# Gathering 127 of 128 partitions from GpSimd, and the last partition's rows from SyncE

## The chip, the cores and the metric

The kernel runs on one core of one Trainium2 chip. The metric is device time in microseconds (us). A core has TensorE (PE, with its weight loads shown apart as PEld), VectorE (DVE), ScalarE (ACT), GpSimd (POOL), SyncE (SP) and 16 DMA engines that all queues share.

## The reference

The operation is the front of a recommender: a small MLP on 13 dense features, 26 embedding lookups per sample, all pairwise dot products of the 27 vectors of a sample, and a projection of these. The batch B is 2048, each of the 26 tables has 6250 rows of D = 128 float32 (512 bytes a row), and the output is 2048 x 512.

```python
h = jax.nn.relu(dense @ W0 + b0)          # 13 -> 512
h = jax.nn.relu(h @ W1 + b1)              # 512 -> 256
b_mlp_out = h @ W2 + b2                   # 256 -> 128
emb = jax.vmap(lambda tbl, idx: tbl[idx])(emb_tables, emb_indices)
sparse = jnp.transpose(emb, (1, 0, 2))    # (2048, 26, 128)
T = jnp.concatenate([b_mlp_out[:, None, :], sparse], axis=1)
Z = jnp.einsum('bnd,bmd->bnm', T, T)
row, col = jnp.triu_indices(N, k=1)       # N = 27
Z_flat = Z[:, row, col]                   # 351 pairs
combined = jnp.concatenate([b_mlp_out, Z_flat], axis=1)
return combined @ Wp + bp                 # 479 -> 512
```

Indices at or above 6250 are clamped to the last row of their table.

## The kernel before

The batch is cut into 16 tiles of 128 samples, one sample on each SBUF partition. Two buffers, `rows[0]` and `rows[1]` (128 x 26 x 128), take the even and the odd tiles. TensorE, ScalarE, VectorE and SyncE each run a loop of 8 steps, with an even tile (s = 0) and an odd tile (s = 1) in each step; GpSimd's program is unrolled. Every engine's order is written out by hand and held together with semaphores.

- **GpSimd** issues 26 indirect DMAs for each tile (L194). One of them reads 128 indices from `row_idx`, one a partition, and fetches 128 table rows of 512 bytes into `rows[s]`. From the third tile on it first waits for `transposed` (L189), that is, until TensorE has read all of the tile two before.
- **TensorE** waits for the gathers of a group of 4 tables (L245), transposes them into PSUM (L249, 7 groups a tile, the last with 2 tables), VectorE and ScalarE copy alternate groups into `vecT` (L374, L327), and then come 128 small matmuls of each sample's vectors with themselves (gram, L258), the transposes of the pairs (L265) and the projection (L262, L270). In an even tile the MLP of both tiles (L220, L224, L229) lies between the transpose groups.
- **ScalarE** copies the projected tile to `out_sb[s]` (L341); then it copies the next step's `features` (L316).
- **SyncE** loads the index pieces and the 45 pieces of `Wp` and `bp` (L163 to L168) and then stores each tile (L174), waits for the store and gives `out_sb` free.

TensorE starts its loop when all `Wp` loads have landed (L234).

Of the kernel before, what the change touches and what calls it, by code (L numbers as in the profile page):

```python
# [19 lines left out]
def recommender_kernel(nc, dense, indices, w0, b0, w1, b1, w2, b2, tables, wp, bp, out):  # L20
    fp32 = mybir.dt.float32
    i32 = mybir.dt.int32
    ALU = mybir.AluOpType
    ACT = mybir.ActivationFunctionType

    P = 128
    Q = 32
    BATCH, FEATURES = dense.shape
    TABLES, VOCAB, D = tables.shape
    H0, H1, OUT = w0.shape[1], w1.shape[1], wp.shape[1]  # L30
    TILES = BATCH // P
    SLOTS = 2
    STEPS = TILES // SLOTS
# [7 lines left out]
    GROUPS = -(-TABLES // GROUP)  # L41
# [2 lines left out]
    assert GROUPS == MLP_MM  # L44
    MLP_EV = K0 + K1 + SLOTS
    MLP_LOADS = 5 + K1
    PIECES = [(0, 2), (2, 13), (13, TABLES)]

    idx_columns = indices.rearrange("n (p t) -> p n t", t=TILES)
    table_rows = tables.rearrange("t v d -> (t v) d")  # L50
    out_rows = out.rearrange("(p t) n -> t p n", t=TILES)

    def group_tables(k):
        return range(k * GROUP, min(TABLES, (k + 1) * GROUP))

    ctx = ExitStack()
    with ctx:  # L57
        def sb(name, shape, dt=fp32):
            return ctx.enter_context(nc.sbuf_tensor(name, shape, dt))
# [4 lines left out]
        def sem(name):  # L64
            return ctx.enter_context(nc.semaphore(name))

        def slot_sems(name):
            return [sem(f"{name}{s}") for s in range(SLOTS)]
# [3 lines left out]
        clamped = sb("clamped", [P, TABLES, TILES])  # L72
        table_i = sb("table_i", [P, TABLES], i32)
        table = sb("table", [P, TABLES])
        table_plus = sb("table_plus", [P, TABLES, TILES])
        row_idx = sb("row_idx", [P, TABLES, TILES], i32)
        dense_sb = sb("dense_sb", [P, TILES, FEATURES])
        denseT = sb("denseT", [FEATURES + 1, TILES * P])
        features = sb("features", [FEATURES + 1, SLOTS * P])
# [34 lines left out]
        idx_clamped = sem("idx_clamped")  # L114
        idx_wrapped = sem("idx_wrapped")
        idx_ready = sem("idx_ready")
        denseT_done = sem("denseT_done")
        denseT_copied = sem("denseT_copied")

# [14 lines left out]
        pairs_copied = sem("pairs_copied")  # L134
        projected = sem("projected")
        out_copied = sem("out_copied")
        out_sb_free = sem("out_sb_free")
        stored = slot_sems("stored")

        def wp_loads():  # L140
# [18 lines left out]
        @block.sync  # L159
        def _(sp):  # L160
            for k in (0, 2):
                first, last = PIECES[k]
                sp.dma_start(raw_idx[:, first:last, :], idx_columns[:, first:last, :]).then_inc(idx_loaded[k], 16)  # L163
            sp.dma_start(wp_mlp[:, :], wp[0:D, :]).then_inc(wp_loaded, 16)
            sp.dma_start(wp_pair[PAIRS:PAIRS + 1, CHUNKS - 1, :], bp.rearrange("(a n) -> a n", a=1))\
                .then_inc(wp_loaded, 16)
            for chunk, part, step, count, first in WP_LOADS:
                sp.dma_start(wp_pair[part:part + step * (count - 1) + 1:step, chunk, :],  # L168
                             wp[first:first + count, :]).then_inc(wp_loaded, 16)

            with sp.Fori(0, STEPS) as i:
                for s in range(SLOTS):
                    sp.wait_ge(out_copied, SLOTS * i + s + 2)
                    sp.dma_start(out_rows[bass.ds(SLOTS * i + s, 1), :, :].rearrange("a p n -> (a p) n"),  # L174
                                 out_sb[s][:, :]).then_inc(stored[s], 16)
                    sp.wait_ge(stored[s], 16 * (i + 1))
                    sp.sem_inc(out_sb_free, 1)

        @block.gpsimd
        def _(pool):  # L180
            pool.memset(ident[:, :], 0.0).then_inc(ident_zeroed, 1)
            pool.iota(table_i[:, :], [[1, TABLES]], base=0, channel_multiplier=0).then_inc(table_i_ready, 1)
            pool.wait_ge(ident_zeroed, 1)
            pool.affine_select(out=ident[:, :], in_=ident[:, :], compare_op=ALU.not_equal, fill=1.0, base=0,
                               pattern=[[-1, P]], channel_multiplier=1).then_inc(ident_ready, 1)
            for t in range(TILES):
                s = t % SLOTS
                if t >= SLOTS:
                    pool.wait_ge(transposed, GROUPS * (t - SLOTS + 1))  # L189
                for n in range(TABLES):  # L190
                    for k, (first, last) in enumerate(PIECES):
                        if t == 0 and n == first:
                            pool.wait_ge(idx_ready, k + 1)
                    pool.indirect_dma_start(  # L194
                        out=rows[s][:, n, :], out_offset=None, in_=table_rows,
                        in_offset=bass.IndirectOffsetOnAxis(ap=row_idx[:, n, t:t + 1], axis=0),
                    ).then_inc(gathered[s][n // GROUP], 16)

        @block.tensor
        def _(pe):  # L200
# [31 lines left out]
            with pe.Fori(0, STEPS) as i:  # L232

                pe.wait_ge(wp_loaded, 16 * (2 + len(WP_LOADS)))  # L234
                pe.wait_ge(ones_ready, 2)
                pe.wait_ge(gram_zeroed, 1)
                for s in range(SLOTS):
                    for k in range(GROUPS):
                        g = GROUPS * s + k
                        if s == 0:  # L240
                            mlp_block(i, k)
                        if k == GROUPS - 1:

                            pe.wait_ge((copied_dve, copied_act)[(g - 1) % 2], GROUPS * i + (g - 1) // 2 + 2)
                        pe.wait_ge(gathered[s][k], 16 * len(group_tables(k)) * (i + 1))  # L245

                        pe.wait_ge((copied_dve, copied_act)[g % 2], GROUPS * i + g // 2 + 1)
                        for n in group_tables(k):
                            mm = pe.transpose(trans_ps[g % 2][:, n % GROUP, :], rows[s][:, n, :], ident[:, :])  # L249
                        mm.then_inc(transposed, 1)  # L250


                    pe.wait_ge(mlp_copied, MLP_EV * i + K0 + K1 + s + 2)
                    pe.wait_ge((copied_dve, copied_act)[g % 2], GROUPS * i + g // 2 + 2)
                    for g in range(Q):
                        for j in range(P // Q):
                            v = vecT[s][:, Q * j + g, :]
                            mm = pe.matmul(gram_ps[Q * j:Q * j + N, g // 16, (g % 16) * N:(g % 16 + 1) * N],  # L258
                                           v, v, start=True, stop=True)
                    mm.then_inc(gram_done, 1)  # L260
                    pe.wait_ge(out_copied, SLOTS * i + s + 1)
                    pe.matmul(out_ps[:, :], vecT[s][:, :, 0], wp_mlp[:, :], start=True, stop=False)  # L262
                    pe.wait_ge(packed, SLOTS * i + s + 1)
                    for c in range(CHUNKS):
                        mm = pe.transpose(pair_ps[0:PAIRS, c, :], pairs[:, c, :], ident[:, :])  # L265
                    mm.then_inc(pairs_done, 1)
                    pe.wait_ge(pairs_copied, SLOTS * i + s + 2)
                    for c in range(CHUNKS):
                        k = PAIRS + (c == CHUNKS - 1)
                        mm = pe.matmul(out_ps[:, :], pairT[0:k, c, :], wp_pair[0:k, c, :],  # L270
                                       start=False, stop=(c == CHUNKS - 1))
                    mm.then_inc(projected, 1)

        @block.scalar
        def _(act):
# [11 lines left out]

            for first in (mlp_copied, copied_act, out_copied):
                act.sem_inc(first, 1)
            act.sem_inc(out_sb_free, SLOTS)  # L290

            act.wait_ge(ones_ready, 1)
            for h in range(TILES // 4):
# [20 lines left out]
            with act.Fori(0, STEPS) as i:  # L314
# [3 lines left out]
                for s in range(SLOTS):  # L318
# [18 lines left out]
                    act.activation(pairs[:, :, :].rearrange("p c (r k) -> p (c r) k", k=HALF), src, ACT.Copy)\  # L337
                        .then_inc(packed, 1)
                    act.wait_ge(projected, SLOTS * i + s + 1)
                    act.wait_ge(out_sb_free, SLOTS * i + s + 1)  # L340
                    act.activation(out_sb[s][:, :], out_ps[:, :], ACT.Copy).then_inc(out_copied, 1)  # L341

        @block.vector
        def _(dve):
            for first in (copied_dve, turned, pairs_copied):
                dve.sem_inc(first, 1)
            dve.wait_ge(table_i_ready, 1)
            dve.tensor_copy(table[:, :], table_i[:, :]).then_inc(table_ready, 1)
# [2 lines left out]
            for k, (first, last) in enumerate(PIECES):  # L351
# [8 lines left out]
                dve.wait_ge(idx_wrapped, k + 1)  # L360
                dve.scalar_tensor_tensor(out=row_idx[:, first:last, :], in0=plus, scalar=float(VOCAB), in1=x,
                                         op0=ALU.mult, op1=ALU.add).then_inc(idx_ready, 1)
            dve.memset(denseT[:, :], 1.0).then_inc(ones_ready, 1)
            dve.memset(pairT[:, :, :], 1.0).then_inc(ones_ready, 1)
            dve.memset(gram_ps[:, :, :], 0.0).then_inc(gram_zeroed, 1)
            with dve.Fori(0, STEPS) as i:
                for s in range(SLOTS):
                    for k in range(GROUPS):
                        g = GROUPS * s + k
                        if g % 2 == 0:  # L370
# [3 lines left out]
                            dve.tensor_copy(vecT[s][:, :, 1 + GROUP * k:1 + GROUP * k + m].rearrange("d b n -> d n b"),  # L374
                                            trans_ps[0][:, 0:m, :]).then_inc(copied_dve, 1)

                    dve.wait_ge(gram_done, SLOTS * i + s + 1)
                    src = bass.AP(tensor=gram_ps[:, :, :].tensor, offset=gram_ps[:, :, :].offset,
                                  ap=[list(gram_ps[:, :, :].ap[0]), [1, N], [512, 2], [N, 16]])
# [30 lines left out]
```

## Time and profile before

| | before |
|---|---|
| median of 3 runs | 544.38 us (543.7 to 544.45) |
| the profiled execution's own time | 543.29 us |
| its span | 541.5 us |
| POOL busy | 393.6 us (73%), 416 gathers |
| PE busy | 340.8 us (63%) |
| ACT busy | 120.2 us (22%) |
| DVE busy | 93.4 us (17%) |
| 16 DMA engines, gather queue | 34.4% |

The span is what the profiler saw from the first to the last instruction; the execution took 1.8 us more. Busy shares are means over the whole span, so they say which engine has room and not yet which one sets the time: that is read from the chain and the waits.

### The profile page before, as it was taken

How to read it: one execution, taken by the hardware profiler on the slowest of the kernel's cores; microseconds unless marked ns; L12 is line 12 of the kernel's file. 1: busy time of each engine (PE TensorE's matmuls, PEld its weight loads, DVE VectorE, ACT ScalarE, POOL GpSimd, SP SyncE). 2: the span in 40 equal slices, each digit the busy share in tenths (PEclk: the TensorE clock that was granted, in tenths of full speed). 3: DMA queues.
4: the chain of work that ended last, by engine and by line, in shares of the span. 5: the costliest groups of instructions: out<-in, count | busy, mean ns of one | idle time of the engine just before them, and what ended most of it. 6: DMA issues, size and time to landing. Idle time of an engine off the chain costs nothing.

```text
span 541.5 us, 11395 instructions
## 1 busy us (share of the span) xinstructions
PE 340.8 (63%) x4944; PEld 213.5 (39%) x4944; DVE 93.4 (17%) x101; ACT 120.2 (22%) x181; POOL 393.6 (73%) x423
## 2 busy tenths in 40 slices
PE   4096557642798427974479735897269852797426
PEld 2073344421455214642336423364144721455223
DVE  4021212121112111121012111121121121112111
ACT  2032213120132211322113121232112320132211
POOL 6777777777777777777777777777777777777740
PEclk9558768995658856596565965578565885659857
DMA  7433434333343333434334343333434333343320
GB/s 167 64 55 53 73 57 72 52 72 54 51 72 54 71 53 53 71 53 71 53 62 65 50 73 53 71 54 55 70 52 73 52 72 55 50 71 53 72 39 19
DMA packets 21253, 33.59 MB, mean 62 GB/s; under 512 B 11150, under 2 KB 12046, under 8 KB 21244
## 3 DMA queue, kind: packets, MB, share of 16 engines
q0 software_dynamic: 13312, 27.29, 34.4%
q1 hardware_dynamic: 5104, 5.30, 3.0%
q10 hardware_dynamic: 2828, 0.88, 0.7%
q8 instruction: 5, 0.08, 0.1%
q14 instruction: 4, 0.03, 0.0%
HBM read 29.25 MB, written 4.19 MB: 62 GB/s over the span
## 4 chain that ended last, share of the span: by engine, by line
POOL 71%; issue 23%; PE 2%; DMA 1%; DVE 1%; ACT 0%; POOLq 0%; SPq 0%
POOL rows L194 71%; PE out_ps L270 1%; DMA raw_idx<-in_r_emb_indices_dram 1%; DMA rows<-in_L_rec_emb_tables_dram,row_idx 1%; PE gram_ps L258 1%; PE trans_ps L249 0%; POOLq L57 0%; DVE vecT L374 0%; DVE prod L380 0%; ACT pairs L337 0%; ACT vecT L327 0%; PE pair_ps L265 0%; ACT out_sb L341 0%; DVE pairT L382 0%; SPq L163 0%
## 5 line engine op out<-in xcount | busy, mean ns | idle before, releaser
L194 POOL DMA_INDIRECT rows<-in_L_rec_emb_tables_dram,row_idx x416 | 392.8, 944 | 128.7 <-issue 126.2
L249 PE MATMUL trans_ps<-ident,rows 128*128 128x128 f32 x416 | 96.0, 374 | 114.2 <-DMA rows<-in_L_rec_emb_tables_dram,row_idx 96.6
L249 PEld LDWEIGHTS trans_ps<-ident,rows 128*128 128x128 f32 x416 | 65.2, 189 | 160.1 <-issue 99.7
L374 DVE COPY vecT<-trans_ps 128x512 f32<-128x512 f32 (+1 forms) x56 | 61.3, 1094 | 320.5 <-PE trans_ps L249 320.5
L327 ACT ACTIVATE vecT<-trans_ps 128x512 f32<-128x512 f32 (+1 forms) x56 | 61.9, 1105 | 133.0 <-PE trans_ps L249 133.0
L270 PE MATMUL out_ps<-wp_pair,pairT 117*128 117x512 f32 (+1 forms) x96 | 71.5, 904 | 10.4 <-DVE pairT L382 10.4
L258 PE MATMUL gram_ps<-vecT 128*27 128x27 f32 x4096 | 57.7, 210 | 20.4 <-ACT vecT L327 6.8
L258 PEld LDWEIGHTS gram_ps<-vecT 128*27 128x27 f32 x4096 | 50.9, 122 | 30.5 <-issue 20.9
L220 PE MATMUL mlp_ps<-features,w_sb 14*128 14x256 f32 x64 | 36.8, 674 | 22.1 <-DMA wp_pair<-in_L_rec_Wp_dram 15.2
L224 PE MATMUL mlp_ps<-h,w_sb 128*128 128x256 f32 x128 | 46.1, 524 | 0.0
L270 PEld LDWEIGHTS out_ps<-wp_pair,pairT 117*128 117x128 f32 (+1 forms) x96 | 24.3, 269 | 39.7 <-issue 26.1
L224 PEld LDWEIGHTS mlp_ps<-h,w_sb 128*128 128x128 f32 x128 | 34.5, 285 | 6.0
L380 DVE STREAM_TRANSPOSE prod<-gram_ps 128x864 f32<-128x864 f32 x16 | 17.3, 1083 | 85.3 <-PE gram_ps L258 85.3
L220 PEld LDWEIGHTS mlp_ps<-features,w_sb 14*128 14x128 f32 x64 | 15.1, 292 | 40.1 <-issue 22.6
L341 ACT ACTIVATE out_sb<-out_ps 128x512 f32<-128x512 f32 x16 | 9.6, 597 | 93.2 <-PE out_ps L270 93.2
L330 ACT ACTIVATE prod<-prod 128x169 f32<-128x169 f32 x16 | 5.5, 344 | 96.0 <-DVE prod L380 96.0
L265 PE MATMUL pair_ps<-ident,pairs 128*117 128x128 f32 x48 | 9.8, 314 | 24.1 <-ACT pairs L337 24.1
L305 ACT ACTIVATE h<-mlp_ps 128x256 f32<-128x256 f32 x32 | 12.4, 386 | 50.5 <-PE mlp_ps L220 50.5
L265 PEld LDWEIGHTS pair_ps<-ident,pairs 128*117 128x117 f32 x48 | 6.5, 187 | 36.7 <-ACT pairs L337 36.7
L262 PE MATMUL out_ps<-wp_mlp,vecT 128*128 128x512 f32 x32 | 20.9, 735 | 0.0
L308 ACT ACTIVATE h<-mlp_ps,b_sb 128x256 f32<-128x256 f32 x16 | 7.6, 474 | 36.9 <-PE mlp_ps L224 36.9
L382 DVE COPY pairT<-pair_ps 117x384 f32<-117x384 f32 x16 | 8.9, 558 | 30.5 <-PE pair_ps L265 30.5
(24 smaller groups left out, 64.2 us busy)
## 6 DMA issues: line engine op xcount, KB each, us to landing
rows<-in_L_rec_emb_tables_dram,row_idx POOLq DMA_INDIRECT x416, 3.4
out_dram<-out_sb SPq DMA_DIRECT2D x16, 256.0 KB, 2.5
w_sb<-in_L_rec_W_dram ACTq DMA_DIRECT2D x1, 512.0 KB
wp_pair<-in_L_rec_Wp_dram SPq DMA_DIRECT2D x14, 26.0 KB
wp_mlp<-in_L_rec_Wp_dram SPq DMA_DIRECT2D x1, 256.0 KB
w_sb<-in_L_rec_W_dram ACTq DMA_DIRECT2D x1, 128.0 KB
wp_pair<-in_L_rec_Wp_dram SPq DMA_DIRECT2D x6, 18.0 KB
raw_idx<-in_r_emb_indices_dram SPq DMA_DIRECT2D x1, 104.0 KB, 3.7
```

Source lines behind the costliest of these rows:

```text
L194: pool.indirect_dma_start(out=rows[s][:, n, :], out_offset=None, in_=table_rows, in_offset=bass.IndirectOffsetOnAxis(ap=row_idx[:, n, t:t ...
L220: mm = pe.matmul(dst, w0_sb[:, c * P:(c + 1) * P], features[:, :], start=True, stop=True)
L224: mm = pe.matmul(dst, w1_sb[:, k, (c - K0) * P:(c - K0 + 1) * P], h0[:, k, :], start=(k == 0), stop=(k == K0 - 1))
L249: mm = pe.transpose(trans_ps[g % 2][:, n % GROUP, :], rows[s][:, n, :], ident[:, :])
L258: mm = pe.matmul(gram_ps[Q * j:Q * j + N, g // 16, (g % 16) * N:(g % 16 + 1) * N], v, v, start=True, stop=True)
L262: pe.matmul(out_ps[:, :], vecT[s][:, :, 0], wp_mlp[:, :], start=True, stop=False)
L265: mm = pe.transpose(pair_ps[0:PAIRS, c, :], pairs[:, c, :], ident[:, :])
L270: mm = pe.matmul(out_ps[:, :], pairT[0:k, c, :], wp_pair[0:k, c, :], start=False, stop=(c == CHUNKS - 1))
L305: act.activation(h0[:, c, :], src, ACT.Relu).then_inc(mlp_copied, 1)
L327: act.activation(vecT[s][:, :, 1 + GROUP * k:1 + GROUP * k + m].rearrange("d b n -> d n b"), trans_ps[1][:, 0:m, :], ACT.Copy).then_inc(co ...
L374: dve.tensor_copy(vecT[s][:, :, 1 + GROUP * k:1 + GROUP * k + m].rearrange("d b n -> d n b"), trans_ps[0][:, 0:m, :]).then_inc(copied_dve, 1)
L380: dve.transpose(prod[:, 0:N, :], src).then_inc(turned, 1)
```

## The change

GpSimd's gathers take partitions 0 to 126 only. Partition 127 of every tile and table is now fetched by SyncE with one plain DMA a row (26 a tile, 416 in all), at a byte offset that it loads into a register from a small table `edge_start`. VectorE computes that table once at the start with four operations on partition 0, from indices that SyncE loads into `edge_raw`. The stores of the output move from SyncE to ScalarE. TensorE's first group of each tile waits for all 26 rows of partition 127 (`edge_gathered`), and SyncE waits, ahead of a tile's rows, until the buffer has been transposed (`edge_free`, which VectorE raises).

```diff
+    BULK = P - 1
+    ROW_BYTES = 4 * D
...
         @block.sync
...
+            sp.dma_start(edge_raw[:, :, :], idx_columns[BULK:P, :, :]).then_inc(edge_loaded, 16)
...
             with sp.Fori(0, STEPS) as i:
+                sp.wait_ge(edge_step, 4)
                 for s in range(SLOTS):
-                    sp.wait_ge(out_copied, SLOTS * i + s + 2)
-                    sp.dma_start(out_rows[bass.ds(SLOTS * i + s, 1), :, :].rearrange("a p n -> (a p) n"),
-                                 out_sb[s][:, :]).then_inc(stored[s], 16)
-                    sp.wait_ge(stored[s], 16 * (i + 1))
-                    sp.sem_inc(out_sb_free, 1)
+
+                    sp.wait_ge(edge_free[s], i + 1)
+                    _, starts = nc.values_load_multi_w_load_instructions(
+                        edge_start[:, bass.ds(SLOTS * i + s, 1), 0:TABLES].rearrange("a b n -> a (b n)"),
+                        engines=[mybir.EngineType.SP], min_val=0, max_val=(TABLES * VOCAB - 1) * ROW_BYTES,
+                        skip_runtime_bounds_check_because="clamped to its table's rows by VectorE")
+                    for n, start in enumerate(starts):
+                        sp.dma_start(rows[s][BULK:P, n, :].bitcast(u8),
+                                     table_bytes[:, bass.ds(start, ROW_BYTES)]).then_inc(edge_gathered[s], 16)
...
                     pool.indirect_dma_start(
-                        out=rows[s][:, n, :], out_offset=None, in_=table_rows,
-                        in_offset=bass.IndirectOffsetOnAxis(ap=row_idx[:, n, t:t + 1], axis=0),
+                        out=rows[s][0:BULK, n, :], out_offset=None, in_=table_rows,
+                        in_offset=bass.IndirectOffsetOnAxis(ap=row_idx[0:BULK, n, t:t + 1], axis=0),
                     ).then_inc(gathered[s][n // GROUP], 16)
...
                         pe.wait_ge(gathered[s][k], 16 * len(group_tables(k)) * (i + 1))
+                        if k == 0:
+                            pe.wait_ge(edge_gathered[s], 16 * TABLES * (i + 1))
...
                     act.wait_ge(projected, SLOTS * i + s + 1)
-                    act.wait_ge(out_sb_free, SLOTS * i + s + 1)
+                    act.wait_ge(stored[s], 16 * (i + 1))
                     act.activation(out_sb[s][:, :], out_ps[:, :], ACT.Copy).then_inc(out_copied, 1)
+                    act.wait_ge(out_copied, SLOTS * i + s + 2)
+                    act.dma_start(out_rows[bass.ds(SLOTS * i + s, 1), :, :].rearrange("a p n -> (a p) n"),
+                                  out_sb[s][:, :]).then_inc(stored[s], 16)
...
+                    dve.wait_ge(transposed, SLOTS * GROUPS * i + GROUPS * (s + 1))
+                    dve.sem_inc(edge_free[s], 1)
                     dve.wait_ge(gram_done, SLOTS * i + s + 1)
```

SyncE's loop, in the program order of its queue, stood like this before (the last row of the `Wp` loads, then the body of the loop with its two stores; ISA and REGISTER_ALU rows are waits and register work):

```order
L168 DMA wp_pair<-in_L_rec_Wp_dram 1x512
L171 UNCONDITIONAL_BRANCH
L171 ISA
L174 ISA
L174 DMA out_dram<-out_sb 128x512
L176 ISA
L173 REGISTER_ALU
L174 ISA
L174 DMA out_dram<-out_sb 128x512
```

In the changed kernel the same place reads:

```order
L181 DMA wp_pair<-in_L_rec_Wp_dram 1x512
L184 UNCONDITIONAL_BRANCH
L188 REGISTER_ALU
L189 ISA
L189 TENSOR_LOAD edge_start
L194 DMA rows<-in_L_rec_emb_tables_dram 1x512 x26
L189 ISA
L189 TENSOR_LOAD edge_start
L194 DMA rows<-in_L_rec_emb_tables_dram 1x512 x26
```

The first tile's 26 rows stand behind all loads of `Wp`, and each tile has one register load and 26 DMAs in place of a store.

ScalarE's queue at the end of an even tile and the start of the odd one stood like this before:

```order
L337 ACTIVATE pairs<-prod 128x351
L341 ACTIVATE out_sb<-out_ps 128x512
L325 REGISTER_ALU
L327 ACTIVATE vecT<-trans_ps 128x4x128
```

In the changed kernel the store has come between the copy of the output and the next tile's first copy:

```order
L358 ACTIVATE pairs<-prod 128x351
L361 ISA
L362 ACTIVATE out_sb<-out_ps 128x512
L364 ISA
L364 DMA out_dram<-out_sb 128x512
L346 REGISTER_ALU
L348 ACTIVATE vecT<-trans_ps 128x4x128
```

## Rows read from the trace of the kernel before

**Rows 1.** The page, part 1: busy time, share and instructions of each engine

```profile
span 541.5 us, 11395 instructions
PE 340.8 (63%) x4944; PEld 213.5 (39%) x4944; DVE 93.4 (17%) x101; ACT 120.2 (22%) x181; POOL 393.6 (73%) x423
```

**Rows 2.** The chain that ended last: shares of the span by engine

```profile
POOL 71%; issue 23%; PE 2%; DMA 1%; DVE 1%; ACT 0%; POOLq 0%; SPq 0%
```

**Rows 3.** Line 194 alone: durations in ns, idle before, landing

```profile
L194 POOL DMA_INDIRECT rows<-in_L_rec_emb_tables_dram,row_idx x416: 940/944/1097, 3.6 to 521.9; - x139
  issue: 126.2, 414
DMA to landing us min/median/max: 2.4/3.4/4.1
```

**Rows 4.** Timeline, first and last gather and last copy: start, duration (us)

```profile
3.60 1.10 POOL L194 DMA_INDIRECT rows<-in_L_rec_emb_tables_dram,row_idx  x1 [2.19 <-DVE row_idx L361]
...
521.89 0.94 POOL L194 DMA_INDIRECT rows<-in_L_rec_emb_tables_dram,row_idx  x1 [0.30 <-issue]
...
538.22 0.60 ACT L341 ACTIVATE out_sb<-out_ps 128x512 f32<-128x512 f32 x1 [5.87 <-PE out_ps L270]
```

**Rows 5.** The waits: who waited for whom, us in total, times, longest

```profile
PE trans_ps L249 <- DMA rows<-in_L_rec_emb_tables_dram,row_idx: 96.6, 29, 4.7
```

**Rows 6.** DMA queues: packets, MB, share of 16 engines' span

```profile
q0 software_dynamic: 13312, 27.29, 34.4%
q1 hardware_dynamic: 5104, 5.30, 3.0%
```

**Rows 7.** Timeline of SyncE's queue: issues of loads of `Wp`

```profile
4.13 0.37 SPq L168 DMA_DIRECT2D wp_pair<-in_L_rec_Wp_dram  x1
...
12.50 0.25 SPq L168 DMA_DIRECT2D wp_pair<-in_L_rec_Wp_dram  x1
...
13.53 0.79 SPq L168 DMA_DIRECT2D wp_pair<-in_L_rec_Wp_dram  x1
...
24.31 0.42 SPq L168 DMA_DIRECT2D wp_pair<-in_L_rec_Wp_dram  x1
```

**Rows 8.** Line 174, the stores: issue durations in ns, landing in us

```profile
L174 SPq DMA_DIRECT2D out_dram<-out_sb x16: 332/332/409, 61.1 to 539.0; - x16
DMA to landing us min/median/max: 2.0/2.5/3.6
```

**Rows 9.** Timeline of TensorE and ScalarE around an even tile and its neighbours

```profile
395.52 0.66 PE L249 MATMUL trans_ps<-ident,rows 128*128 128x128 f32 x2 [1.34 <-DVE vecT L374]
...
411.05 0.40 ACT L316 ACTIVATE features<-denseT 14x256 f32 x1
411.50 1.22 PE L220 MATMUL mlp_ps<-features,w_sb 14*128 14x256 f32 x2 [0.98 <-ACT features L316]
...
441.77 1.14 PE L249 MATMUL trans_ps<-ident,rows 128*128 128x128 f32 x8
```

**Rows 10.** Timeline of TensorE in the first two tiles

```profile
25.99 1.21 PE L220 MATMUL mlp_ps<-features,w_sb 14*128 14x256 f32 x2 [15.23 <-DMA wp_pair<-in_L_rec_Wp_dram]
...
27.13 1.11 PE L249 MATMUL trans_ps<-ident,rows 128*128 128x128 f32 x4
...
42.84 0.41 PE L249 MATMUL trans_ps<-ident,rows 128*128 128x128 f32 x2 [0.20 <-ACT vecT L327]
...
60.12 1.04 PE L249 MATMUL trans_ps<-ident,rows 128*128 128x128 f32 x8
...
62.14 1.06 PE L249 MATMUL trans_ps<-ident,rows 128*128 128x128 f32 x8 [0.98 <-ACT vecT L327]
```

**Rows 11.** Timeline of VectorE ahead of its loop

```profile
4.95 0.27 DVE L354 TENSOR_SCALAR clamped<-raw_idx 128x208 f32<-128x208 int32 x1 [0.31 <-DMA raw_idx<-in_r_emb_indices_dram]
5.25 0.38 DVE L357 SCALAR_TENSOR_TENSOR table_plus<-clamped,table 128x208 f32<-128x208 f32 x1
...
6.40 1.76 DVE L363 MEMSET denseT<- 14x2048 f32 x1 [0.36 <-issue]
```

More of the change, by code:

```diff
@@ L22, in recommender_kernel @@
     i32 = mybir.dt.int32
+    u8 = mybir.dt.uint8
     ALU = mybir.AluOpType
@@ L51, in recommender_kernel @@
     out_rows = out.rearrange("(p t) n -> t p n", t=TILES)
+    table_bytes = tables.rearrange("t v d -> (t v d)").rearrange("(a n) -> a n", a=1).bitcast(u8)
     def group_tables(k):
@@ L76, in recommender_kernel @@
         row_idx = sb("row_idx", [P, TABLES, TILES], i32)
+        edge_raw = sb("edge_raw", [1, TABLES, TILES], i32)
+        edge_clamped = sb("edge_clamped", [1, TABLES, TILES])
+        edge_table = sb("edge_table", [1, TABLES, TILES])
+        edge_start = sb("edge_start", [1, TILES, 32], i32)
         dense_sb = sb("dense_sb", [P, TILES, FEATURES])
@@ L116, in recommender_kernel @@
         idx_ready = sem("idx_ready")
+        edge_loaded = sem("edge_loaded")
+        edge_step = sem("edge_step")
+        edge_gathered = slot_sems("edge_gathered")
+        edge_free = slot_sems("edge_free")
         denseT_done = sem("denseT_done")
@@ L136, in recommender_kernel @@
         out_copied = sem("out_copied")
-        out_sb_free = sem("out_sb_free")
         stored = slot_sems("stored")
@@ L289, in _ @@
                 act.sem_inc(first, 1)
-            act.sem_inc(out_sb_free, SLOTS)
+            for s in range(SLOTS):
+                act.sem_inc(stored[s], 16)
             act.wait_ge(ones_ready, 1)
@@ L339, in _ @@
                     act.wait_ge(projected, SLOTS * i + s + 1)
-                    act.wait_ge(out_sb_free, SLOTS * i + s + 1)
+                    act.wait_ge(stored[s], 16 * (i + 1))
                     act.activation(out_sb[s][:, :], out_ps[:, :], ACT.Copy).then_inc(out_copied, 1)
+                    act.wait_ge(out_copied, SLOTS * i + s + 2)
+                    act.dma_start(out_rows[bass.ds(SLOTS * i + s, 1), :, :].rearrange("a p n -> (a p) n"),
+                                  out_sb[s][:, :]).then_inc(stored[s], 16)
+            for s in range(SLOTS):
+                act.wait_ge(stored[s], 16 * (STEPS + 1))
         @block.vector
         def _(dve):
-            for first in (copied_dve, turned, pairs_copied):
+            for first in (copied_dve, turned, pairs_copied, *edge_free):
                 dve.sem_inc(first, 1)
@@ L362, in _ @@
                                          op0=ALU.mult, op1=ALU.add).then_inc(idx_ready, 1)
+            dve.wait_ge(edge_loaded, 16)
+            dve.tensor_scalar(edge_clamped[:, :, :], edge_raw[:, :, :], float(VOCAB - 1), float(-VOCAB), ALU.min, ALU.max)\
+                .then_inc(edge_step, 1)
+            dve.wait_ge(edge_step, 1)
+            dve.scalar_tensor_tensor(out=edge_table[:, :, :], in0=edge_clamped[:, :, :], scalar=0.0,
+                                     in1=table[0:1, :].unsqueeze(2).to_broadcast([1, TABLES, TILES]),
+                                     op0=ALU.is_lt, op1=ALU.add).then_inc(edge_step, 1)
+            dve.wait_ge(edge_step, 2)
+            dve.scalar_tensor_tensor(out=edge_table[:, :, :], in0=edge_table[:, :, :], scalar=float(VOCAB),
+                                     in1=edge_clamped[:, :, :], op0=ALU.mult, op1=ALU.add).then_inc(edge_step, 1)
+            dve.wait_ge(edge_step, 3)
+            dve.tensor_scalar(edge_start[:, :, 0:TABLES].rearrange("a t n -> a n t"), edge_table[:, :, :],
+                              float(ROW_BYTES), None, ALU.mult).then_inc(edge_step, 1)
             dve.memset(denseT[:, :], 1.0).then_inc(ones_ready, 1)
```

## The prediction

> **What bounds the kernel now.** I read the page's busy times first, then the chain that ended last, then the line of the gathers, then the waits. POOL is the busiest engine with 393.6 of 541.5 us [rows 1], but 73% alone does not make it the bound. The chain does: 71% of the span is POOL and 23% is "issue" [rows 2], and line 194 shows what that issue is. There are 416 gathers of 944 ns each, and 126.2 us of idle time in 414 gaps, 0.30 us a gap, in which POOL waits for nothing that the profile shows [rows 3]. So the gathers run at a fixed pace: first start 3.60, last start 521.89 [rows 4], 518.29 / 415 = 1.249 us from one to the next, and 32.5 us a tile of 26. Neither of GpSimd's waits on `transposed` shows. TensorE on its side waited 96.6 us for gathers that had not landed [rows 5]. The reader is to see that the time is 3.6 us of start, 415 periods of 1.249 us, and 19.6 us from the last gather's start to the end of the span (541.5 - 521.89); the profiled execution's own time, 543.29 us, is 1.8 us more, and it stands 1.1 us (0.2%) under the median of the runs, 544.38.
>
> **How far the bound can move.** TensorE is next. An even tile, with the MLP, goes from 411.50 to 441.77, 30.3 us with next to no waiting for gathers [rows 9]. An odd tile that need not wait for them would do four groups of transposes in the time from 60.12 to 62.14, twice over: two groups take 2.0 us [rows 10] (the row of 8 at 60.12 is two groups), so the last of seven starts some 7 us in, and from an odd tile's last transposes to the next step's first matmul it is 411.50 - 395.52 = 16.0 us [rows 9]. That makes 23.0 us, and a pair of tiles 53.3 us against the 65.0 us that GpSimd needs. TensorE takes over at 53.3 / 52 = 1.025 us a gather.
>
> **The gathers with 127 partitions.** The trace holds no gather with another number of rows, so this price is bounded from two sides. What a gather of 128 is made of can be read: 13312 packets / 416 = 32 packets of 27.29 MB / 13312 = 2050 bytes, that is four rows each, two packets on each of the 16 engines [rows 6]. 128 divides evenly over 16 engines; 127 is prime, so either one engine gets a row less, or all 127 rows go to a single engine. In the first case generation falls by 1/128 of 0.944 us at most, 7 ns a gather and 3 us in all. In the second GpSimd may be spared the work for 15 further engines. The nearest rows for that are SyncE's issues of `Wp` pieces: 13 rows took 0.37 us and the one-row piece 0.25 us [rows 7] (the row at 4.13 is one of 14 pieces of 13 rows, that at 12.50 the piece of one row), 10 ns for each further row with its engine. The same generator needs only 332 ns for a store of 128 rows [rows 8], so rows as such cost it little. Taking 10 ns for each of 15 engines gives 0.15 us a gather and a period of 1.10 us; that is the value I take. GpSimd does this work in software and may need more for each engine, so the far end is the one where TensorE takes over; the near end is no saving at all.
>
> If one engine takes the whole gather, it also lands later. 34.4% of 16 x 541.5 us over 13312 packets is 224 ns a packet of four rows [rows 6], 56 ns a row; 127 rows in turn on one engine are 7.1 us, against two packets or 0.45 us now: up to 6.7 us more. In the middle of the kernel this is hidden: GpSimd looks for `transposed` of a tile only after another tile's gathers, some 29 us at the new period. Were that cover gone, every tile would pay it. It is paid once, behind the last gather. Throughput holds if consecutive gathers take different engines: 7.1 us of work every 16 x 1.10 us.
>
> [...]
>
> **SyncE's rows.** 416 single-row DMAs: the cheapest one-row issue took 0.25 us, the dearest 0.42 [rows 7], plus 0.04 us between two. 26 of them are 7.5 to 12 us. The register load of 26 offsets has no row; from nothing to the whole room left in a tile (below) is its bound, and I take a few us. With landing at 2.5 us [rows 8] a tile needs 10 to 20 us. SyncE may start when the same slot's tile before is transposed, and TensorE wants the rows about one tile period plus four gathers later, 33 us or more. Hidden, with over 10 us to spare. If it were not, each us would be paid sixteen times.
>
> **The start.** SyncE's last `Wp` load starts at 24.31 [rows 7] and ends at 24.7; the load of `edge_raw` adds 0.4 us. Then the first tile's rows: 25.1 + load + 7.5 to 12 + 2.5 = 36 to 43 us. TensorE's first transposes move from 27.13 to about 38, 11 us later; the seven groups with the MLP take 42.84 - 27.13 = 15.7 us [rows 10], and so `transposed` is complete at 54 us. GpSimd wants it after 52 gathers, at 3.6 + 52 x 1.10 = 61 us: just hidden, and comfortably so at 1.249 (68.5 us). VectorE's four new operations, of 0.27 to 0.38 us like those before them [rows 11] and up to twice that as they have 416 elements, put off its memsets by 1 to 3 us, which ends long before TensorE's loop.
>
> **ScalarE's stores.** Each adds an issue of 0.33 to 0.41 us [rows 8] and a short wait for its own copy, about 0.6 us. Behind it stand the next tile's copy and, after an odd tile, the `features` at 411.05, for which TensorE waited 0.98 us [rows 9]: 0.6 us on TensorE's chain, which has 11.7 us of room a pair at the old period and 3.9 at 1.10. Free unless TensorE is the bound; then 16 x 0.6, or about 10 us at most. SyncE's old wait for a store, 2.5 us, blocked nobody, and so nothing is won there.
>
> **The sum.** 3.6 + 415 x 1.10 + 19.6 + 6.7 + 1.8 = 488.2 us. I forecast 488. The other end of this case is TensorE's chain: 38 + 8 x 53.3 + 3.3 (from the last copy, 538.22, to 541.5 [rows 4]) + 1.8 = 469.5, and up to 479 with the stores on it; it is reached from a period of 1.056 us down.
>
> **The rivals.**
> 1. **The gather stays as dear and lands later** (slower). GpSimd still writes 127 pairs of descriptors and perhaps something for all 16 engines, so the period stays 1.249 - 0.007 us, and the last gather lands 6.7 us later: 543.3 - 3 + 6.7 = 547, or 550 with no saving of a row. This decides when the period falls by less than 6.7 / 415 = 16 ns. For it speaks that the gather's 944 ns have never varied with anything but the first two [rows 3], so nothing shows a part that belongs to the engines; against it, 10 ns an engine in the only rows that vary their number [rows 7]. [...]
> 2. **The split stays over 16 engines, nothing changes**: 543.3 - 3 to 543.3, a period shorter by 0 to 7 ns and no late landing. For it: the two packets an engine [rows 6] could simply be one row short.
> 3. **GpSimd's generation takes a slower path for a count that is not a multiple of 16**: if a row that is now worth 944 / 128 = 7.4 ns cost 10, the gather is 1.27 us, the period 1.57 and the time 680. No row speaks for it beyond the regular pace of 128.
> 4. **SyncE becomes the bound**: it would need over 32.5 / 26 = 1.25 us a row, register load included. The dearest issue of any `Wp` piece is 0.79 us [rows 7], one with spread partitions. At 1.5 us a row the time would be 16 x 39 + 40 = 664.
> 5. **TensorE is the bound** (period under 1.056): 468 to 479, part of my own case.
>
> **How the numbers follow.** The gather gets cheaper by more than 16 ns, forecast and rival 5 together: 0.62, own range 466 to 537. Rival 1: 0.18. Rival 2: 0.10, half of it within 0.2% (the least that a measurement of this kernel tells from no change), half a gain of some 0.4%. Rival 3: 0.06. Rival 4: 0.04. Faster 0.66, same 0.05, slower 0.29. The range 466 to 552 takes in the forecast, rivals 1, 2 and 5, and leaves out rivals 3 and 4; some of the first case can fall outside its own range.
>
> **What would show it.** The duration of one gather: about 0.79 us with the gap still at 0.30 (forecast), 0.94 (rivals 1 and 2), over 0.95 (rival 3). Gather landing: 3.4 us as now means 16 engines, about 10 means one. TensorE's first transposes near 38 us. The waits: if GpSimd now waits for transposes, TensorE is the bound; if TensorE waits for single rows in every tile, SyncE is. I am wrong if the number of rows or engines has no part in GpSimd's 944 ns, or if SyncE's register load is over 10 us.

## The result and the profile after

The changed kernel takes 1212.9 us against 544.0: a ratio of 2.233, 95% interval 2.229 to 2.237. The forecast was 488 us with a range of 466 to 552 and a chance of 0.66 for faster, so it missed in size and in sign.

The page of the changed kernel, parts 1 and 3 (columns as in [rows 1] and [rows 6]):

```profile
span 1209.6 us, 12280 instructions
PE 367.5 (30%) x4944; PEld 228.0 (19%) x4944; DVE 96.9 (8%) x105; ACT 122.3 (10%) x181; POOL 1061.0 (88%) x423
...
q0 software_dynamic: 113152, 30.25, 14.8%
```

The chain that ended last, as in [rows 2]:

```profile
POOL 86%; issue 11%; DMA 2%; PE 1%; DVE 0%; POOLq 0%; ACT 0%; DVEq 0%
```

The gathers' line in the changed kernel, the counterpart of [rows 3]:

```profile
L212 POOL DMA_INDIRECT rows<-in_L_rec_emb_tables_dram,row_idx x416: 2544/2548/2707, 3.9 to 1188.1; - x139
  issue: 125.9, 413
  PE trans_ps L269: 0.6, 2
DMA to landing us min/median/max: 6.6/7.0/8.6
```

The time lies in one row. A gather of 127 rows lasts 2.548 us, where one of 128 lasted 0.944; the gap of 0.30 us between two is what it was. The period is (1188.1 - 3.9) / 415 = 2.853 us, and 3.9 us of start, 415 periods of 2.853 (1184.2) and 21.5 from the last gather's start to the end make 1209.6 us. GpSimd was the bound and still is, and 415 x (2.853 - 1.249) = 666 us of the 668 that the span grew by are in its 415 periods. TensorE now waits 706.3 us for gathers, against 96.6 [rows 5]:

```profile
PE trans_ps L269 <- DMA rows<-in_L_rec_emb_tables_dram,row_idx: 706.3, 87, 11.5
```

The queue's packets say what a gather of 127 holds that one of 128 does not: 113152 / 416 = 272 packets against 32 [rows 6], and 30.25 MB / 416 = 72.7 KB, though 127 rows are 65.0 KB. A gather of 128 rows moved 27.29 MB / 416 = 65.60 KB [rows 6] for rows of 65,536 bytes, about 64 bytes more. I take these for 16 increments of its semaphore, 4 bytes each, and allow the same here. What is left of the 7.7 KB, some 7.6 KB in 240 packets, equals 15 x 127 entries of 4 bytes (7620 bytes), eight to a packet: 15 x 16 = 240 packets. So bytes and packets both fit one engine with all the rows and an entry of 4 bytes for each row on each of the 15 others.

SyncE's new work, its register load and its row DMAs (durations in ns: least, median and most):

```profile
L189 SPq TENSOR_LOAD <-edge_start x16: 3011/3240/3534, 27.7 to 1047.7; - x16
...
L194 SPq DMA_DIRECT2D rows<-in_L_rec_emb_tables_dram x416: 224/225/1412, 30.9 to 1060.1; - x139
```

### The profile page after: what moved, and what is told of

Read it like the earlier page. It is cut to its first block, busy times and chain, and to the rows that moved or that the text cites. A ratio compares the mean times of both kernels' runs of the same rounds, so it can differ in the third digit from the quotient of the medians.

```text
span 1209.6 us, 12280 instructions
## 1 busy us (share of the span) xinstructions
PE 367.5 (30%) x4944; PEld 228.0 (19%) x4944; DVE 96.9 (8%) x105; ACT 122.3 (10%) x181; POOL 1061.0 (88%) x423
## 3 DMA queue, kind: packets, MB, share of 16 engines
q0 software_dynamic: 113152, 30.25, 14.8%
q1 hardware_dynamic: 3671, 1.32, 0.8%
## 4 chain that ended last, share of the span: by engine, by line
POOL 86%; issue 11%; DMA 2%; PE 1%; DVE 0%; POOLq 0%; ACT 0%; DVEq 0%
POOL rows L212 86%; DMA rows<-in_L_rec_emb_tables_dram,row_idx 2%; PE trans_ps L269 0%; PE gram_ps L278 0%; PE out_ps L290 0%; POOLq L62 0%; DMA raw_idx<-in_r_emb_indices_dram 0%; DVE vecT L413 0%; DVE prod L421 0%; ACT pairs L358 0%; ACT vecT L348 0%; PE pair_ps L285 0%; ACT out_sb L362 0%; DVE pairT L423 0%; ACT prod L351 0%
## 5 line engine op out<-in xcount | busy, mean ns | idle before, releaser
L212 POOL DMA_INDIRECT rows<-in_L_rec_emb_tables_dram,row_idx x416 | 1060.2, 2548 | 129.1 <-issue 125.9
L269 PE MATMUL trans_ps<-ident,rows 128*128 128x128 f32 x416 | 112.1, 417 | 756.3 <-DMA rows<-in_L_rec_emb_tables_dram,row_idx 706.3
L269 PEld LDWEIGHTS trans_ps<-ident,rows 128*128 128x128 f32 x416 | 70.8, 208 | 815.7 <-DMA rows<-in_L_rec_emb_tables_dram,row_idx 458.2
L290 PE MATMUL out_ps<-wp_pair,pairT 117*128 117x512 f32 (+1 forms) x96 | 61.3, 789 | 10.4 <-DVE pairT L423 10.4
L278 PE MATMUL gram_ps<-vecT 128*27 128x27 f32 x4096 | 54.5, 226 | 18.3 <-ACT vecT L348 6.9
L242 PE MATMUL mlp_ps<-h,w_sb 128*128 128x256 f32 x128 | 55.0, 608 | 0.0
L242 PEld LDWEIGHTS mlp_ps<-h,w_sb 128*128 128x128 f32 x128 | 40.2, 329 | 8.4
L282 PE MATMUL out_ps<-wp_mlp,vecT 128*128 128x512 f32 x32 | 25.6, 892 | 0.0
L247 PE MATMUL mlp_ps<-h,w_sb 128*128 128x256 f32 x32 | 15.3, 634 | 0.0
```

The lines of the kernel that those rows point to most:

```text
L212: pool.indirect_dma_start(out=rows[s][0:BULK, n, :], out_offset=None, in_=table_rows, in_offset=bass.IndirectOffsetOnAxis(ap=row_idx[0:BUL ...
L242: mm = pe.matmul(dst, w1_sb[:, k, (c - K0) * P:(c - K0 + 1) * P], h0[:, k, :], start=(k == 0), stop=(k == K0 - 1))
L247: mm = pe.matmul(dst, w2_sb[:, k, :], h1[:, k, :], start=(k == 0), stop=(k == K1 - 1))
```

## The experiments

The theory after reading this: the cost lies in the gather of 127 rows itself, because 127 has no divisor from 2 to 16 and one engine gets all its rows. The rivals: SyncE's 416 DMAs, ScalarE's stores or the new waits slow GpSimd; or any count but a multiple of 16 is dear; or each missing row costs.

**Only the gather.** The kernel before, with 127 partitions from the third tile on. It leaves partition 127 with old rows, and its outputs with them.

```diff
-                        out=rows[s][:, n, :], out_offset=None, in_=table_rows,
-                        in_offset=bass.IndirectOffsetOnAxis(ap=row_idx[:, n, t:t + 1], axis=0),
+                        out=rows[s][0:last, n, :], out_offset=None, in_=table_rows,
+                        in_offset=bass.IndirectOffsetOnAxis(ap=row_idx[0:last, n, t:t + 1], axis=0),
```

with `last = P if t < SLOTS else P - 1`.

> The kernel before, with only one thing changed: from the third tile on GpSimd gathers partitions 0 to 126; partition 127 keeps the rows of the slot's first tile, so its outputs are not the reference's. If the gather of 127 rows is itself what became dear (my theory), a gather lasts 2.55 us, the period is 2.85, and the time is 3.6 + 52 x 1.25 + 364 x 2.85 + 22 = about 1128 us. The rival, that SyncE's single-row DMAs or ScalarE's stores slow GpSimd down, expects gathers of 0.94 us and about 544 us.

Measured: 1125.0 us, ratio 2.072 (2.066 to 2.077). The line of the gathers in this kernel:

```profile
L195 POOL DMA_INDIRECT rows<-in_L_rec_emb_tables_dram,row_idx x416: 940/2540/2552, 3.7 to 1101.8; - x139
DMA to landing us min/median/max: 2.5/6.6/7.9
```

With none of SyncE's rows in the program the gather is as long, 2.540 us against 2.548. The forecast of 1128 came out within 3 us.

**Everything but the gather.** The changed kernel with 128 partitions again; SyncE's rows go to a tile that nobody reads.

```diff
-                        out=rows[s][0:BULK, n, :], out_offset=None, in_=table_rows,
+                        out=rows[s][:, n, :], out_offset=None, in_=table_rows,
...
-                        sp.dma_start(rows[s][BULK:P, n, :].bitcast(u8),
+                        sp.dma_start(edge_rows[s][:, n, :].bitcast(u8),
```

> The changed kernel with gathers of all 128 partitions again; SyncE's 416 rows go to a tile of their own that nothing reads, with all the waits kept. If the gather is the cause, this runs as the kernel before: 544 us, within 0.5% (a start of TensorE 16 us later, hidden before GpSimd's third tile; 0.3 us for the store at the end). The rival, that the single rows, the stores or the waits cost the time, expects 1150 us or more.

Measured: 542.4 us, ratio 0.9994 (0.9978 to 1.001): no change. The start is late as the prediction had it, and hidden. TensorE's first transposes, the last of the first tile, and the gathers' line in this kernel:

```profile
38.33 1.11 PE L270 MATMUL trans_ps<-ident,rows 128*128 128x128 f32 x4 [10.13 <-DMA edge_rows<-in_L_rec_emb_tables_dram]
...
53.44 0.41 PE L270 MATMUL trans_ps<-ident,rows 128*128 128x128 f32 x2 [0.20 <-ACT vecT L349]
```

```profile
L213 POOL DMA_INDIRECT rows<-in_L_rec_emb_tables_dram,row_idx x416: 940/944/1320, 3.6 to 522.2; - x139
```

These two runs settle where the time went. The 364 gathers of 127 rows in the first cost 1125.0 - 543.4 = 581.6 us, 1.60 us each, which is the difference of the periods; 52 more at this price make 1208 us, against 1212.9 in the changed kernel. All the rest of the change costs nothing that can be measured.

**The sweep over counts.** One kernel, one profile, another count in each tile. It leaves rows out, so only its gathers are of interest, and it ran once. The 26 gathers of a tile agree within 0.03 us (the very first, 1.14 us, aside).

```diff
+    SPAN = [(0, c) for c in (128, 128, 127, 126, 124, 120, 112, 96, 80, 64, 48, 32, 16, 8, 4, 2)]
```

> The kernel before, with another number of gathered partitions in each tile: 128, 128, 127, 126, 124, 120, 112, 96, 80, 64, 48, 32, 16, 8, 4, 2; the others keep earlier rows, so most outputs are not the reference's. Only the gather's duration and its packets in each tile are of interest. Theory A (what matters is whether the count is a multiple of 16): 112, 96, 80, 64, 48, 32 and 16 fall evenly from 0.94 us and have 32 packets or fewer, while 127, 126, 124 and 120 all stand near 2.5 us with some 272 packets. Theory B (what matters is the largest divisor up to 16): 127 stands at 2.55, 126 (14) and 120 (15) are cheap, 124 (4) lies between. Theory C (each missing row costs): cost grows from 127 down to 120.

One gather each from the tiles with 128, 127, 126, 124, 120, 112 and 64 rows (start, duration in us):

```profile
60.14 0.94 POOL L196 DMA_INDIRECT rows<-in_L_rec_emb_tables_dram,row_idx  x1 [0.30 <-issue]
...
100.21 2.55 POOL L196 DMA_INDIRECT rows<-in_L_rec_emb_tables_dram,row_idx  x1 [0.30 <-issue]
...
149.32 0.98 POOL L196 DMA_INDIRECT rows<-in_L_rec_emb_tables_dram,row_idx  x1 [0.30 <-issue]
...
200.05 1.28 POOL L196 DMA_INDIRECT rows<-in_L_rec_emb_tables_dram,row_idx  x1 [0.30 <-issue]
...
230.34 0.98 POOL L196 DMA_INDIRECT rows<-in_L_rec_emb_tables_dram,row_idx  x1 [0.30 <-issue]
...
260.73 0.92 POOL L196 DMA_INDIRECT rows<-in_L_rec_emb_tables_dram,row_idx  x1 [0.30 <-issue]
...
350.55 0.90 POOL L196 DMA_INDIRECT rows<-in_L_rec_emb_tables_dram,row_idx  x1 [0.30 <-issue]
```

Theory A falls: 126 and 120 are no multiples of 16 and cost 0.98. Theory C falls: 126 is far cheaper than 127. Theory B stands, with the divisor in this way: take the largest divisor of the count up to 16 as the number of engines and look at the rows that each gets. The profile does not tell which engines a gather uses; here and below their number is the theory's, and the times and packets are what it is measured by.

| rows | engines by theory B | rows each | mean us |
|---|---|---|---|
| 128 | 16 | 8 | 0.941 |
| 127 | 1 | 127 | 2.542 |
| 126 | 14 | 9 | 0.978 |
| 124 | 4 | 31 | 1.282 |
| 120 | 15 | 8 | 0.980 |
| 112 | 16 | 7 | 0.925 |
| 64 | 16 | 4 | 0.900 |
| 16 | 16 | 1 | 0.838 |

The counts left out of the table, 96, 80, 48 and 32 on 16 engines, fall evenly from 0.912 to 0.864 us, and 8, 4 and 2 rows, one on each of as many engines, take 0.851, 0.874 and 0.850.

The time follows rows each and not rows: from 128 to 127 rows it is (2.542 - 0.941) / 119 = 13.5 ns for each further row on the engine, and 0.83 us remain at none. 64 rows in place of 128 save 4%. With 1 or 16 engines this formula holds within 0.015 us. With a number between them the gather takes up to 0.04 us more (120 rows: 0.980 against 0.941), and why stays open.

The packets fit as well. The gathers' queue from 144.7 to 177.6 us (the 26 gathers of 126 rows) and from 178.1 to 218.8 us (those of 124):

```profile
q0 software_dynamic: 1296, 1.71, 32.7%
...
q0 software_dynamic: 2071, 1.67, 19.2%
```

That is 1296 / 26 = 50 and 2071 / 26 = 80 packets a gather, with a gather more or less at the edges. By the theory nine rows on the fullest engine make two packets of up to eight rows, 31 make four; with as many packets on every engine and 16 increments, 16 x 2 + 16 = 48 and 16 x 4 + 16 = 80 are due.

**Place and width.** A second sweep, with counts picked so that this formula could fail. It leaves rows out too, and ran once.

```diff
+    PLAN = [(128, 0, 128), (128, 0, 128), (127, 1, 128), (112, 16, 128), (127, 0, 64), (128, 0, 64), (125, 0, 128),
+            (121, 0, 128), (113, 0, 128), (111, 0, 128), (104, 0, 128), (97, 0, 128), (88, 0, 128), (63, 0, 128),
+            (33, 0, 128), (15, 0, 128)]
```

> The kernel before with another gather in each tile (rows, first destination partition, floats a row): (128, 0, 128) twice, (127, 1, 128), (112, 16, 128), (127, 0, 64), (128, 0, 64), (125, 0, 128), (121, 0, 128), (113, 0, 128), (111, 0, 128), (104, 0, 128), (97, 0, 128), (88, 0, 128), (63, 0, 128), (33, 0, 128), (15, 0, 128). Rows that are not fetched stay as they were and the 64-float gathers read other rows, so outputs are not the reference's. My theory: GpSimd spreads over the largest divisor of the count up to 16, takes 0.83 us and 13.4 ns for each row on an engine, whatever the row's size or place: 127 at partition 1 2.54; 112 at 16 0.92; 127 of half a row 2.54; 128 of half a row 0.94; 125 1.17; 121 0.98; 113 2.35; 111 1.33; 104 and 88 0.95; 97 2.13; 63 0.93; 33 0.87; 15 0.85. Rival 1, that the end of the range is what counts, expects 127 at partition 1 (which ends at 127) at 0.94. Rival 2, that the time goes with the bytes on one engine, expects 127 of half a row at 1.7 or less.

A gather each of 127 rows to partitions 1 to 127, 127 half rows, 128 half rows and 113 rows:

```profile
100.10 2.54 POOL L199 DMA_INDIRECT rows<-in_L_rec_emb_tables_dram,row_idx  x1 [0.31 <-issue]
...
200.40 2.54 POOL L199 DMA_INDIRECT rows<-in_L_rec_emb_tables_dram,row_idx  x1 [0.30 <-issue]
...
260.03 0.94 POOL L199 DMA_INDIRECT rows<-in_L_rec_emb_tables_dram,row_idx  x1 [0.30 <-issue]
...
399.41 2.36 POOL L199 DMA_INDIRECT rows<-in_L_rec_emb_tables_dram,row_idx  x1 [0.30 <-issue]
```

| rows | rows each | expected us | mean measured |
|---|---|---|---|
| 125 | 25 | 1.17 | 1.192 |
| 121 | 11 | 0.98 | 1.005 |
| 113 | 113 | 2.35 | 2.356 |
| 111 | 37 | 1.33 | 1.350 |
| 104 | 8 | 0.95 | 0.980 |
| 97 | 97 | 2.13 | 2.140 |
| 88 | 8 | 0.95 | 0.970 |
| 63 | 7 | 0.93 | 0.950 |
| 33 | 3 | 0.87 | 0.897 |
| 15 | 1 | 0.85 | 0.861 |

All come out within 0.03 us of what was expected, and those on 3 to 15 engines 0.01 to 0.03 above it. 112 rows to partitions 16 to 127 take 0.925. Neither the place nor the bytes matter, so both rivals fall: half the row costs GpSimd as much time as the whole one. Nor does the time go by packets: 127 half rows make about 140 of them a gather (3599 from 176 to 248 us) in place of 272, and last as long.

**A version that leaves gathers out.** A gather of fewer rows saves nothing, and SyncE has room. So it fetches whole gathers: the last table's 128 rows in five tiles, all else from GpSimd with 128 partitions, and ScalarE stores as in the changed kernel. Since TensorE's loop waits for one count in all steps, SyncE passes the last table's readiness on in every tile.

```diff
+    TAKEN = (2, 5, 8, 11, 14)
...
+                    if n == LAST and t in TAKEN:
+                        continue
...
+                    for q, start in enumerate(starts):
+                        sp.dma_start(rows[s][p + q:p + q + 1, LAST, :].bitcast(u8),
+                                     table_bytes[:, bass.ds(start, ROW_BYTES)]).then_inc(edge_gathered, 16)
```

> Gathers of 128 partitions throughout, but in tiles 2, 5, 8, 11 and 14 the last table's 128 rows are fetched by SyncE one by one and GpSimd leaves that gather out; SyncE relays the last table's readiness to TensorE; ScalarE stores. A gather of fewer partitions saves next to nothing (0.90 against 0.94 us for 64 instead of 128), so only a gather left out altogether should: 5 x 1.249 = 6.2 us, 537 us against 543.4, ratio 0.9885. The rival, that SyncE with 128 x (0.41 + 0.125) = 69 us for such a tile comes too late, expects TensorE some 10 us late in each of these tiles and, if GpSimd has to wait for it, 545 to 580 us.

Measured: 540.0 us, ratio 0.9965 (0.9952 to 0.9978): faster, but by 1.9 us of the 6.2 (0.35% in place of 1.15%). GpSimd never waited for TensorE in this run, so the rival is not the reason. What is missing stands in three gathers of the first tile:

```profile
27.25 1.22 DVE L418 TENSOR_SCALAR edge_clamped<-edge_raw 1x2048 f32<-1x2048 int32 x1 [17.52 <-DMA edge_raw<-in_r_emb_indices_dram]
27.66 1.63 POOL L237 DMA_INDIRECT rows<-in_L_rec_emb_tables_dram,row_idx  x1 [0.30 <-issue]
28.50 2.28 DVE L421 SCALAR_TENSOR_TENSOR edge_table<-edge_clamped,table 1x2048 f32<-1x2048 f32 x1
29.59 2.01 POOL L237 DMA_INDIRECT rows<-in_L_rec_emb_tables_dram,row_idx  x1 [0.30 <-issue]
30.81 2.28 DVE L425 SCALAR_TENSOR_TENSOR edge_table<-edge_table,edge_clamped 1x2048 f32<-1x2048 f32 x1
31.91 3.69 POOL L237 DMA_INDIRECT rows<-in_L_rec_emb_tables_dram,row_idx  x1 [0.30 <-issue]
33.12 2.35 DVE L428 TENSOR_SCALAR edge_start<-edge_table 1x2048 int32<-1x2048 f32 x1
```

They last 1.63 + 2.01 + 3.69 us in place of 3 x 0.94, 4.5 us more, and they lie beside VectorE's four operations on the offsets; the last ends at 35.60, 0.13 us after the last operation.

**The same with a smaller table.** The offsets only of the five tiles.

```diff
-            dve.tensor_scalar(edge_clamped[:, :, :], edge_raw[:, :, :],
+            dve.tensor_scalar(edge_clamped[:, :, :], edge_raw[:, :, TAKEN[0]:TAKEN[-1] + 1:3],
```

> As the whole-gather version, but VectorE computes offsets only for the five tiles that need them: four operations of 1x640 in place of 1x2048. In the version before, GpSimd's gathers at 27.66, 29.59 and 31.91 lasted 1.63, 2.01 and 3.69 us in place of 0.94, 4.5 us in all, while those four operations ran. If VectorE's operations stretch them, the loss goes with their time: with 640 of 2048 elements a third of it or less, 1.4 us, so about 3.1 us are won back: ratio 0.991 against the kernel before. The rival, that the stretch comes from the load of the index row or from the end of SyncE's weight loads, expects the same three long gathers and 0.9965 again.

Measured: 537.4 us, ratio 0.9893 (0.9876 to 0.991). The three gathers beside the operations, now of 1x640, last 1.14, 1.24 and 1.22:

```profile
26.43 1.14 POOL L237 DMA_INDIRECT rows<-in_L_rec_emb_tables_dram,row_idx  x1 [0.30 <-issue]
26.83 0.61 DVE L418 TENSOR_SCALAR edge_clamped<-edge_raw 1x640 f32<-1x640 int32 x1 [16.64 <-DMA edge_raw<-in_r_emb_indices_dram]
...
27.47 0.81 DVE L421 SCALAR_TENSOR_TENSOR edge_table<-edge_clamped,table 1x640 f32<-1x640 f32 x1
...
27.87 1.24 POOL L237 DMA_INDIRECT rows<-in_L_rec_emb_tables_dram,row_idx  x1 [0.30 <-issue]
28.32 0.81 DVE L425 SCALAR_TENSOR_TENSOR edge_table<-edge_table,edge_clamped 1x640 f32<-1x640 f32 x1
...
29.42 1.22 POOL L237 DMA_INDIRECT rows<-in_L_rec_emb_tables_dram,row_idx  x1 [0.30 <-issue]
```

0.8 us are lost in place of 4.5, less than the 1.4 expected, and 6.2 - 0.8 = 5.4 us should be won; 0.0107 x 542.9 = 5.8 us were. The load of the index row and SyncE's weight loads are the same in both versions, so they did not stretch the gathers. So the loss goes with VectorE's operations. This version beats both kernels, the one before by 1.1%.

## Why the prediction was wrong

**The step that failed** is the price of a gather of 127: "GpSimd may be spared the work for 15 further engines ... 0.15 us a gather and a period of 1.10 us". The measured period is 2.853, so the term of the sum that was 415 x 1.10 = 456.5 us measured 1184.2. The sign was wrong in the rule behind it. But for at most 0.04 us, GpSimd's time does not go by how many engines theory B puts to use; it goes by the rows that this leaves to each, at 13.5 ns a row: 8 such steps with 128 rows, 127 with 127. The packets fit this if each step writes an entry on all 16 engines, a row on those in use and 4 bytes on the others, 15 x 127 of them. Rival 1 had "perhaps something for all 16 engines", and gave it no price. That the entries are padding of this kind, and that writing them is what takes GpSimd's time, is inferred from bytes and counts, and so is the number of engines; that the time goes by the count over its largest divisor up to 16 is measured at 25 counts, from 2 to 128 rows.

**Where the 10 ns came from.** I took the slope from SyncE's loads [rows 7], which go through another kind of queue than the gathers (hardware_dynamic and not software_dynamic [rows 6]), and I counted each row more as an engine more; nothing in them separated the two, and no run shows 10 ns for an engine. The far end was wrongly set, too. For the case of all rows on one engine I bounded the gain at where TensorE takes over and the loss at nothing, though the trace held no row that excluded a loss. The rival that had one, a slower path for a count that is not a multiple of 16, was given 10 ns a row for no better reason than to have a number, and 0.06.

**A row misread.** 2050 bytes a packet were a mean of two kinds. The tile from 101 to 133.5 us in the kernel before:

```profile
DMA packets 976, 1.97 MB, mean 61 GB/s; under 512 B 432, under 2 KB 432, under 8 KB 976
...
q0 software_dynamic: 832, 1.71, 35.4%
```

Half of the queue's 832 packets are under 512 bytes (16 of the 432 belong to the one store in the window). A gather is 16 packets of 4 KB, eight rows each, and 16 small ones, the increments by my reading, and not 32 packets of four rows. Read so, it fits one packet of eight rows for each of 16 engines, and raises the question whether the 0.944 us hold eight steps.

**The engines and the landing.** That all 127 rows go to one engine was the case that I took, and times (2.548 us), bytes (72.7 KB) and packets (272) bear it out. With the largest divisor up to 16 as the number of engines, the times of the two sweeps fit within 0.04 us at all 25 counts, and so do the packets at 124 rows, 80 a gather. Their landing was over-priced: 7.0 us from the start against 3.4 [rows 3], where my sign for one engine was about 10. Of the 3.6 us more, 1.6 is the longer generation itself; 2.0 us lie behind it, where I had 6.7. The end of the kernel, from the last gather's start, went from 19.6 only to 21.5 us, since the last projection ran in 2.84 us in place of 4.54: the granted clock was 1.00 there (1203.50 to 1206.34 us), against 0.62 before (533.65 to 538.19 us).

**The parts that held.** The new start at about 38 us and the first tile's last transposes at 54 (38.33 and 53.44 in the kernel with all but the gather). In the changed kernel itself it was 43.41: SyncE came to its first register load 2.0 us later than in that kernel, and the load and the rows took 3.1 us more. 26 row DMAs in 7.5 to 12 us: 10.7 (26 from 457.76 us on), though a single issue took 0.225 us, under the 0.25 that I read from a `Wp` piece. A register load of "a few us": 3.24 us for 26. ScalarE's stores, SyncE's rows and the waits cost nothing: ratio 0.9994. What I had right was all that did not matter; the one unknown that is multiplied by 416 was sized by analogy.

**The rivals.** Rivals 1 and 2 (547 and 540 to 543) expected 0.94 us and fall. Rival 3 had the right sign and the wrong mechanism: a count that is not a multiple of 16 is not dear as such (126 takes 0.98), and its 680 us hold a fifth of the 669 us that were lost. Rival 4 falls: SyncE waited 809.8 us in all for buffers to come free in the changed kernel. Rival 5 falls too, as it needed a period under 1.056 us. Two slips in the prediction's sums changed nothing: by [rows 10] the last of seven transpose groups starts 6.1 us in and not 7, which puts TensorE's border at 1.01 us a gather in place of 1.025, and the chances add up to 0.67 faster and 0.28 slower, where 0.66 and 0.29 stand.

## What to carry to other kernels

Where a change gives the engine that bounds the kernel another shape, and the trace has no instruction of that shape, the price is open on both sides, and a row from another engine is no bound: multiply the worst reading by the count before giving chances. Keep the number of rows of a GpSimd gather a multiple of 16, or at least one with a large divisor up to 16 (112, 120 and 126 rows took 0.92, 0.98 and 0.98 us, 127 took 2.54); do not shave single partitions off it. To relieve GpSimd leave whole gathers out, since nearly all of a gather (0.83 us and the 0.30 gap, of 1.25) is paid whatever it fetches.

## What the runs showed of the hardware

- A gather costs GpSimd 0.83 us + 13.5 ns for each row on an engine, with the largest divisor of the count up to 16 taken as the number of engines. This is measured at 25 counts from 2 to 128 rows, which is from 1 to 127 rows an engine, with up to 0.04 us more where that number is from 2 to 15. Rows of half the size change nothing (127 take 2.54 us, 128 take 0.94), nor does another first partition (127 from partition 1 on take 2.54).
- VectorE's four operations on the offsets stretch a gather that runs beside them: from 0.94 to as much as 3.69 us with 1x2048, to 1.24 with 1x640, and to 1.32 with the 1x416 ones of the kernel with all but the gather. Two of the stretched gathers end 0.13 us after a TENSOR_SCALAR of VectorE does (35.60 with 1x2048, 27.57 with 1x640). Which of the four stretches them was not told apart, as others stand beside stretched gathers too, and why they do was not shown. Not all of VectorE's work does it: the copies from PSUM in the loop (1.17 us each) left the gathers at 0.94 to 0.95.
- A DMA of one row issued by SyncE at a register's offset takes 0.225 us. Beside gathers of 128 rows, 26 of them in a row take 8.2 us (from 463.64 us on), 0.32 each, and loading 26 offsets 2.0 us (the kernel with all but the gather); loading 16 takes 1.23 (the whole-gather version). Beside gathers of 127 rows, in the changed kernel, it is 10.7 us and 3.24. What slows SyncE there was not tested.
